# Second-stage moments in two buffers, the last two tiles finished later, and a bias table in three bf16 parts

## What was changed

In the second stage the mean and variance, the variance plus epsilon and the reciprocal deviation get two buffers each, used by turns, so that the moments of tile t wait for the finish of tile t - 2 and no longer for that of t - 1. Tile 13 is finished one step later, and tiles 14 and 15 in the last step, after the last addition and the last moments; the scatter of tile 14 comes after the deviation of tile 15. The second bias is split into three bf16 parts that sum to it exactly (a copy, and twice a subtraction and a copy), each part is spread into a table of its own by the same two selects, and each bias sum becomes three bf16 matmuls into one bank where it was one fp32 matmul. The bf16 tables lie in the memory of the fp32 weights that the first one lay in, at the same place in the order of GpSimd.

```diff
@@ -134,6 +134,9 @@
         stats = sb("stats", [P, 6])
         mv = sb("mv", [P, 2])
         rstd = sb("rstd", [P, 1])
+        mv2 = [sb(f"mv2_{i}", [P, 2]) for i in range(2)]
+        veps2 = [sb(f"veps2_{i}", [P, 1]) for i in range(2)]
+        rstd2 = [sb(f"rstd2_{i}", [P, 1]) for i in range(2)]
         veps = sb("veps", [P, 1])
         eps = sb("eps", [P, 1])
         minus_half = sb("minus_half", [P, 1])
@@ -150,9 +153,12 @@
         b2_rows = sb("b2_rows", [P, D])
 
 
-        b2_by_tile = w_full[:, 0:4, :].rearrange("p a (b d) -> p (a b) d", d=D)
+        b2_by_tile = [sb_part.rearrange("p a (t d) -> p (a t) d", d=D)
+                      for sb_part in (w_full[:, 2 * i:2 * i + 2, :].bitcast(BF16) for i in range(3))]
+        b2_left = sb("b2_left", [P, D])
+        b2_parts = [sb(f"b2_part{i}", [P, D], BF16) for i in range(3)]
         expert_weight = sb("expert_weight", [P, TILES, E])
-        expert_weight_t = sb("expert_weight_t", [P, P])
+        expert_weight_t = sb("expert_weight_t", [P, P], BF16)
 
 
 
...
@@ -490,12 +496,22 @@
 
             pool.wait_ge(b2_in, 16)
             pool.wait_ge(w_ready, 8)
-            nc.gpsimd.affine_select(out=b2_by_tile, in_=b2_rows[:].unsqueeze(1).broadcast_to([P, TILES, D]),
-                                    compare_op=ALU.is_ge, fill=0.0, base=0, pattern=[[-E, TILES], [0, D]],
-                                    channel_multiplier=1).then_inc(b2_spread, 1)
-            pool.wait_ge(b2_spread, 1)
-            nc.gpsimd.affine_select(out=b2_by_tile, in_=b2_by_tile, compare_op=ALU.is_ge, fill=0.0, base=E - 1,
-                                    pattern=[[E, TILES], [0, D]], channel_multiplier=-1).then_inc(b2_spread, 1)
+            for i in range(3):
+                left = b2_left if i else b2_rows
+                if i:
+                    pool.wait_ge(b2_split, 2 * i - 1)
+                    nc.gpsimd.tensor_tensor(b2_left[:], (b2_left if i > 1 else b2_rows)[:], b2_parts[i - 1][:], ALU.subtract).then_inc(b2_split, 1)
+                    pool.wait_ge(b2_split, 2 * i)
+                nc.gpsimd.tensor_copy(b2_parts[i][:], left[:]).then_inc(b2_split, 1)
+            for i in range(3):
+                if not i:
+                    pool.wait_ge(b2_split, 5)
+                nc.gpsimd.affine_select(out=b2_by_tile[i], in_=b2_parts[i][:].unsqueeze(1).broadcast_to([P, TILES, D]),
+                                        compare_op=ALU.is_ge, fill=0.0, base=0, pattern=[[-E, TILES], [0, D]],
+                                        channel_multiplier=1).then_inc(b2_spread, 1)
+                pool.wait_ge(b2_spread, 2 * i + 1)
+                nc.gpsimd.affine_select(out=b2_by_tile[i], in_=b2_by_tile[i], compare_op=ALU.is_ge, fill=0.0, base=E - 1,
+                                        pattern=[[E, TILES], [0, D]], channel_multiplier=-1).then_inc(b2_spread, 1)
             half(0, 1)
             half(1, 0)
 
@@ -540,10 +556,11 @@
 
             def deviation2(k):
 
+                i = k % 2
                 pool.wait_ge(mv2_ready, k + 1)
-                nc.gpsimd.tensor_tensor(veps[:], mv[:, 1:2], eps[:], ALU.add).then_inc(veps2_ready, 1)
+                nc.gpsimd.tensor_tensor(veps2[i][:], mv2[i][:, 1:2], eps[:], ALU.add).then_inc(veps2_ready, 1)
                 pool.wait_ge(veps2_ready, k + 1)
-                nc.gpsimd.tensor_tensor(rstd[:], veps[:], minus_half[:], ALU.pow).then_inc(rstd2_ready, 1)
+                nc.gpsimd.tensor_tensor(rstd2[i][:], veps2[i][:], minus_half[:], ALU.pow).then_inc(rstd2_ready, 1)
 
             def scatter(t):
 
@@ -553,7 +570,7 @@
 
             AHEAD = PURE + 5
 
-            SCATTERED = (0, 0, 1, 1, 2, 3, 4, 6, 7, 8, 9, 10, 12, 13, 14, 15, 16)
+            SCATTERED = (0, 0, 1, 1, 2, 3, 4, 6, 7, 8, 9, 10, 12, 13, 14, 14, 16)
 
             for t in range(PURE, AHEAD):
                 gather(t)
@@ -1204,13 +1221,13 @@
                     dve.wait_ge(added, 2 * (t - PURE) + 2 * LAG + 1)
                 v.bn_stats(stats[:], acc[:, t, :]).then_inc(stats2_ready, 1)
 
-                after(dve, y2_ready, t)
+                after(dve, y2_ready, t - 1)
                 dve.wait_ge(stats2_ready, t + 1)
-                v.bn_aggr(mv[:], stats[:]).then_inc(mv2_ready, 1)
+                v.bn_aggr(mv2[t % 2][:], stats[:]).then_inc(mv2_ready, 1)
 
             def finish(t):
                 dve.wait_ge(rstd2_ready, t + 1)
-                v.tensor_scalar(xt_all[:, t, :], acc[:, t, :], mv[:, 0:1], rstd[:, 0:1], ALU.subtract, ALU.mult).then_inc(y2_ready, 1)
+                v.tensor_scalar(xt_all[:, t, :], acc[:, t, :], mv2[t % 2][:, 0:1], rstd2[t % 2][:, 0:1], ALU.subtract, ALU.mult).then_inc(y2_ready, 1)
 
             PROMPT = 11
 
@@ -1226,7 +1243,7 @@
                     rows_pure(4, PURE)
                 if job_is(2 * u + 1):
                     hidden(2 * u + 1)
-                if 0 < i <= PROMPT:
+                if 0 < i <= PROMPT or i == TILES - 2:
                     finish(i - 1)
                 if i < TILES:
                     moments(i)
@@ -1236,7 +1253,10 @@
                     bias_pure(4, PURE)
                 if first_add and job_is(2 * u - 1):
                     add(2 * u - 1, min(i + 1, MIXED), pair[1])
-                if PROMPT <= i < TILES:
+                if PROMPT <= i < TILES - 3:
+                    finish(i)
+                if i == TILES - 1:
+                    finish(i - 1)
                     finish(i)
 
         @block.tensor
@@ -1527,9 +1547,11 @@
             def sum_biases(a):
 
                 part = HALVES[a // 2]
-                nc.tensor.matmul(bias_banks[a][:, 0:512], expert_weight_t[part, :],
-                                        b2_by_tile[part, 4 * a:4 * a + 4, :].rearrange("p t d -> p (t d)"),
-                                        start=True, stop=True).then_inc(bias_made, 1)
+                for i in range(3):
+                    last = nc.tensor.matmul(bias_banks[a][:, 0:512], expert_weight_t[part, :],
+                                            b2_by_tile[i][part, 4 * a:4 * a + 4, :].rearrange("p t d -> p (t d)"),
+                                            start=i == 0, stop=i == 2)
+                last.then_inc(bias_made, 1)
 
             pe.wait_ge(consts, 1)
             turn_x(0)
@@ -1594,7 +1616,7 @@
                 out_of_hidden(j, tables[j % 2])
                 if j + 2 < PURE_JOBS:
                     into_hidden(j + 2, (j + 2) // 2 * P)
-            pe.wait_ge(b2_spread, 2)
+            pe.wait_ge(b2_spread, 6)
             pe.wait_ge(weights_t_ready, 1)
             pe.wait_ge(plan_ready, 1)
             sum_biases(0)
```

More of the change, by code:

```diff
@@ L292, in build @@
         hid_ready = [sem(f"hid_ready{i}") for i in range(2)]
-        b2_spread, weights_set, weights_turned, weights_t_ready, bias_made, based, rows_added, bias_added, added = (
-            sem("b2_spread"), sem("weights_set"), sem("weights_turned"), sem("weights_t_ready"), sem("bias_made"),
+        b2_split, b2_spread, weights_set, weights_turned, weights_t_ready, bias_made, based, rows_added, bias_added, added = (
+            sem("b2_split"), sem("b2_spread"), sem("weights_set"), sem("weights_turned"), sem("weights_t_ready"), sem("bias_made"),
             sem("based"), sem("rows_added"), sem("bias_added"), sem("added"))
```

## The program it belongs to

```python
# attention: x (2, 1024, 128)
qkv = (x @ w_qkv).reshape(b, t, 3, H, D)
q, k = jax.nn.elu(q) + 1.0, jax.nn.elu(k) + 1.0
k_cum = jnp.cumsum(k, axis=1)
kv = jnp.cumsum(k[..., None, :] * v[..., :, None], axis=1)
numerator = jnp.einsum('bthj,bthij->bthi', q, kv)
denominator = jnp.einsum('bthj,bthj->bth', q, k_cum)
out = numerator / (denominator[..., None] + 1e-06) * gate
x = _layernorm(x + out.reshape(b, t, H * D) @ w_out)
# experts: h from the first two columns of each row, E = 8
sel = jnp.stack([h, jnp.mod(h + 1, E)], axis=1)
def step(acc, params):
    e, W1e, b1e, W2e, b2e = params
    w = jnp.any(sel == e, axis=1).astype(x.dtype) / TOP_K
    y = jnp.maximum(x_flat @ W1e + b1e, 0.0) @ W2e + b2e
    return (acc + w[:, None] * y, None)
x = _layernorm(x + out_flat)
```

## The kernel as it stood

| what | value |
| --- | --- |
| median of 3 runs | 326.16 us |
| the profiled execution's own time | 326.48 us |
| its span | 324.5 us |
| TensorE busy | 305.0 us (94%) |
| VectorE busy | 234.8 us (72%) |
| ScalarE busy | 197.8 us (61%) |
| GpSimd busy | 124.2 us (38%) |
| share of TensorE in the chain that ended last | 89% |
| mean granted TensorE clock | 0.988 of full speed |

### One profiled run, no edit

One profiled execution on the slowest core, in us unless ns is written; L12 is line 12 of the kernel. 1 busy time (PEld: TensorE's weight loads), 2 busy tenths in 40 slices (PEclk: granted clock), 3 DMA queues, 4 the chain that ended last, 5 costly groups with the idle time before them and its releaser, 6 DMA issues.

```text
span 324.5 us, 14527 instructions
## 1 busy us (share of the span) xinstructions
PE 305.0 (94%) x5853; PEld 285.1 (88%) x5853; DVE 234.8 (72%) x818; ACT 197.8 (61%) x459; POOL 124.2 (38%) x181
## 2 busy tenths in 40 slices
PE   3999999999999999999999999999999999999960
PEld 2789899989999998999999999997899889999950
DVE  3866668777887876887787787879778457777650
ACT  3956756655665566657646665665649877766610
POOL 2717111313233132322313233134652636764543
PEclk9999999999999999999999999999999999999995
DMA  6999500100010010001001000000100100110000
GB/s 200 324 322 397 202 8 8 31 8 20 3 36 18 4 37 3 20 2 34 21 4 34 4 18 14 12 18 18 29 19 27 43 10 25 34 44 16 27 17 16
DMA packets 11696, 17.30 MB, mean 53 GB/s; under 512 B 1488, under 2 KB 7792, under 8 KB 11120
## 3 DMA queue, kind: packets, MB, share of 16 engines
q1 hardware_dynamic: 10096, 13.22, 12.8%
q0 software_dynamic: 1536, 3.17, 3.2%
HBM read 10.05 MB, written 6.33 MB: 50 GB/s over the span
## 4 chain that ended last, share of the span: by engine, by line
PE 89%; DVE 2%; issue 2%; POOL 2%; ACT 1%; DMA 1%; POOLq 0%; SPq 0%; DVEq 0%
PE ps_p L1255 30%; PE ps_p L1487 9%; PE ps_m L1404 9%; PE ps_o L1507 9%; PE ps_o L1321 6%; PE ps_o L1334 5%; PE ps_s L1298 5%; PE ps_t L1398 4%; PE ps_t L1310 4%; PE ps_t L1350 2%; PE ps_m L1350 2%; POOL rstd L546 1%; DMA w_full<-in_L_attn_w_qkv_dram 1%; PE ps_s L1249 1%; DVE expo L1187 1%
## 5 line engine op out<-in xcount | busy, mean ns | idle before, releaser
L450 POOL TENSOR_TENSOR og<-num,rden 128x512 f32<-128x512 f32 x32 | 33.6, 1049 | 126.5 <-DVE num L793 126.5
L579 ACT ACTIVATE expo<-ps_p 128x512 f32<-128x512 f32 x64 | 38.5, 601 | 52.1 <-PE ps_p L1255 52.1
L766 DVE SCALAR_TENSOR_TENSOR qk<-expo,relu 128x512 f32<-128x512 f32 x64 | 44.1, 706 | 16.1 <-ACT relu L580 15.8
L1255 PE MATMUL ps_p<-xt_hi,w_hi 128*128 128x256 f32 x128 | 40.2, 314 | 2.2 <-DVE w_lo L1030 2.2
L1487 PE MATMUL ps_p<-xt_all,w_now 128*128 (+1 forms) x312 | 41.1, 276 | 0.6 <-ACT xt_all L661 0.6
L580 ACT ACTIVATE relu<-ps_p 128x512 f32<-128x512 f32 x64 | 38.8, 606 | 0.0
L1487 PEld LDWEIGHTS ps_p<-xt_all,w_now 128*128 128x128 f32 x312 | 37.9, 192 | 0.8 <-ACT w_now L654 0.8
L1255 PE MATMUL ps_p<-xt_lo,w_hi 128*128 128x256 f32 x128 | 36.8, 287 | 0.0
L1255 PE MATMUL ps_p<-xt_hi,w_lo 128*128 128x256 f32 x128 | 36.7, 287 | 0.0
L585 ACT ACTIVATE v<-ps_p 128x512 f32<-128x512 f32 x32 | 19.2, 600 | 25.0 <-PE ps_p L1255 23.2
L1255 PE MATMUL ps_p<-w_hi,xt_hi 128*128 128x256 f32 (+1 forms) x96 | 33.5, 349 | 0.7 <-ACT relu L580 0.5
(11 more groups left out here) (210 smaller groups left out, 835.7 us busy)
## 6 DMA issues: line engine op xcount, KB each, us to landing
lots<-rows_all SPq DMA_DIRECT2D x4, 1032.0 KB, 10.6
w_tab<-in_L_ffn_W_dram SPq DMA_DIRECT2D x1, 2048.0 KB, 10.3
x_in<-in_L_attn_x_dram SPq DMA_DIRECT2D x8, 128.0 KB, 2.9
w_full<-in_L_attn_w_qkv_dram SPq DMA_DIRECT2D x8, 128.0 KB, 3.1
x_res<-in_L_attn_x_dram SPq DMA_DIRECT2D x16, 64.0 KB, 1.9
w_full<-in_L_attn_w_qkv_dram SPq DMA_DIRECT2D x2, 256.0 KB, 4.4
w_full<-in_L_attn_w_gate_dram SPq DMA_DIRECT2D x2, 256.0 KB, 4.7
wo<-in_L_attn_w_out_dram SPq DMA_DIRECT2D x1, 512.0 KB, 5.6
```

The costliest lines, as they stand in the source:

```text
L450: nc.gpsimd.tensor_tensor(og[:], num[:], rden[:].broadcast_to([P, 2 * LOT, HD]), ALU.mult).then_inc(og_ready, 1)
L579: nc.scalar.activation(expo[f % 2][:], ps_p[f % 2][:], ACT.Exp)
L766: nc.vector.scalar_tensor_tensor(qk[:, LOT * g + f, :, :, :].rearrange("p a b t -> p (a b t)"), expo[f % 2][:], 1.0, relu[f % 2][:], ALU.m ...
L1255: last = nc.tensor.matmul(dst, lhs, rhs, start=(i == 0), stop=(i == 2))
```

## A guess before measuring

The prediction took TensorE, busy for 94% of the span, as the bound. It summed 326.2 + 25.5 - 1.4 = 350.3 us, plus a little for TensorE's restart, to 351 us, range 332 to 356.

## Timing with the edit

Slower: a run takes 2.5% more time than it did.

The kernel became slower: 334.48 us, the median of 6 runs (334.17 to 335.75), beside 326.49 us of the kernel before in runs on the same chips; the ratio is 1.0252, with a 95% interval of 1.0234 to 1.027. The profiled execution took 334.17 us, its span is 332.4 us.

What follows compares the result with a forecast made beforehand.

Steps and rivals of the forecast that it cites:

- TensorE would stand for the second division: Early, at the second division of attention rows: TensorE waits about 25.5 us for GpSimd, and nothing later gives that back.
- the size of one select: Bias table on GpSimd: one large bf16 select takes about 5.0 us, if the 189 ns surplus belongs to 128 elements.
- The other reading of the prediction: Bias table on GpSimd: the 189 ns are a fixed cost, a select takes 2.2 us, TensorE waits about 8.6 us; 333.4 us.
- The five small instructions: On GpSimd ahead of the second division: small instructions of the change, estimated at 1.6 us together.
- The restart: TensorE starting again after its wait for the second division: a little time added, from 350.3 to 351 us.
- The tail: End of the kernel: the last addition, held up by tile 14's finish, and what follows it go about 1.4 us earlier.
- The bias sums: Matmuls that sum the second bias, three bf16 for each fp32 one: counted as nothing.

## Review

### Why the prediction was wrong

The main cause of the slowdown is that GpSimd builds the three bias tables in one go ahead of the second division of attention rows, for which TensorE has to wait: 9.1 us of idle time in one piece, at 34.3 to 43.4 us. With the same instructions placed in stretches where GpSimd is idle and VectorE has no long work in SBUF the kernel took 324.15 us, 0.9927 of before, and with the old bias table in the old place 324.75 us.

- That TensorE would stand for the second division, and that nothing later gives the wait back, was right. The distance between the traces was 9.57 us at the transposes behind that division, and still 9.69 us at the last matmuls into the hidden layer.
- The step that failed is the size of one select. The prediction took the 189 ns by which a bf16 select of 128 columns was longer than an fp32 one as a cost of its 128 elements, and came to about 5.0 us for 2048, and so to a wait of 25.5 us. The six selects took 2.00 to 2.45 us, the undisturbed ones exactly the 2.00 us that fp32 took, and the wait was 9.3 us. One short instruction cannot tell a cost per element from a fixed one, and a row with 2048 elements was there, if only in fp32. The trace before the change also had an fp32 select of 121 columns that took 389 ns, so the bf16 type was not the only difference to weigh.
- The other reading of the prediction, a fixed cost and 2.2 us for each select, had been worked out as 8.6 us of waiting and 333.4 us, near the measured 334.48; it was given too little weight. That the six took 2.2 us on average is luck all the same: no undisturbed select showed a fixed surplus, and three took 2.34 to 2.45 us because they ran beside VectorE instructions with two SBUF inputs; placed away from these, all six took 2.01 us. The five small instructions took 2.1 us until the first select began, where 1.6 were estimated. Written with greater-or-equal in place of greater-than, the small bf16 select still took 478 ns, so it was not the comparison either. Why it is slow stays open.
- The restart was named, and got 0.7 us that no row stood behind. After 9.1 us without work TensorE's granted clock was 0.50, 1.2 GHz, from 43.4 to 45.4 us and 1.00 again by 47.8, and the stretch from the transposes to the next projection took 4.35 us where it had taken 3.29 at full clock: 1.1 us. The Trainium skill, in "TensorE: Matmul & The Clock Gate", Part 1, says that half rate is the idle state of that clock and that activity lifts it; the trace agrees with its 0.50 and 1.00.
- The tail gave 1.8 us where 1.4 was forecast. The mechanism was the forecast one: the last addition no longer waits for the finish of tile 14, and starts 0.26 us behind its product where it had started 1.54 us behind it. Its product ended 0.6 us earlier too, since the addition that it waits for was no longer behind the finish of tile 13. What the forecast left out is that the stores of tiles 14 and 15 now stand one behind the other at the end: the last finish came 2.3 us earlier, counted from the last matmuls into the hidden layer, and the last store 1.8.
- The bias sums were counted as nothing. The twelve bf16 matmuls took 0.6 us less than the four fp32 ones, of which the trace lists eight: between the first bias sum and the first matmul behind the last one lay 3.73 us after and 4.33 before.
- In numbers: 326.49 + 9.3 + 1.1 - 0.6 - 1.8 = 334.5 us, beside the measured 334.48.

### What to carry to other kernels

Before work is added to an engine that is idle most of the time, look at the one gap in which it would lie, and at the next instruction there for which the bottleneck waits: here the gap had 1.2 us to spare, while GpSimd was 38% busy over the span. Look also at what VectorE does in that gap, since here GpSimd's selects held up VectorE instructions that worked in SBUF alone. Price an instruction by the row nearest to it in size, not by the growth of a short one.

### What the runs showed of the hardware

A GpSimd select and some VectorE instructions that read and write SBUF held each other up. In the run that put a pair of selects behind each of three later half rounds, two selects ran from 53.56 to 57.65 us. Beside the first a 128x128 normalization with two column scalars took 2.19 us in place of 0.34, and beside the second a 128x1 addition of two SBUF columns took 1.97 us in place of 0.16 and ended with the select. Beside the selects of the changed kernel three of the instructions that make queries and keys from two 128x512 SBUF tiles took 6.09 us together, where one takes 0.69 us alone, and the selects stretched to 2.34 and 2.45 us. VectorE instructions with a PSUM input were not touched: the product of the scores with the causal mask took 0.69 us with a select beside it and without. The Trainium skill, in "GPSIMD Engine Reference", section 1, says that the SBUF interfaces of GpSimd are shared with VectorE, and that it is two SBUF inputs or a two-port mode that collide; the rows with two SBUF inputs agree, and among them even an addition of one column waited for a whole select. The normalization has one SBUF tile and two column scalars; no row here shows whether it ran in a two-port mode.

TensorE's granted clock fell after shorter waits as well. It was 0.50, 1.2 GHz, after 5.3 us of idle time in the run with two bias parts in place of three. In the run with a pair of selects behind each of three half rounds it was 0.50 from 62 to 64 us, after a stretch from 56 to 62 us with a 2.1 us wait, but stayed at 1.00 after a 1.7 us wait.
